# Moving a residual sum from GpSimd to TensorE, with the side stages placed anew

## The chip, the cores and the metric

One core of a Trainium2 chip runs the kernel. The metric is the device time in microseconds of one execution. The kernel before took 2161.1 us (median of three runs, 2159.59 to 2163.99).

## The reference

128 images of 64 tokens and one class token (L = 65), 64 channels. Tokens come from an input of 4 features by a matrix and a mean; then a layer norm, then a Mamba-like block: two more norms, an input projection, a causal convolution of 4 taps, silu, a selective scan with 48 states for each of 128 inner channels, a gate and an output projection. Its sum with its input, x1, goes through a norm and a mixing in the frequency domain, and the block returns x1 + out2. The whole is a residual sum, followed by a mixture of 8 small experts of which each token takes two. What the change touches is this part:

```python
x = x + y @ w_out                      # x1
...
out2 = ff @ fc2_w * bn2_s + bn2_b
return x + out2
...
h = h + _L0_attn_ref(_layernorm(h, axis=-1), ...)
```

So the sum wanted is H + x1 + bn2_b + ff·fc2, where H is the token embedding. The kernel keeps hx = H + x1 + bn2_b in SBUF and adds it later in PSUM, with the identity matrix, to the inverse transform.

## The kernel before, in words

The images go in 8 blocks of 16. A block's scan is 48 steps n, one for each state, over a tile of 128 partitions x 1024. In one step
- VectorE multiplies the du row in PSUM with B (line 1054, "ps<-ps,Bt"), and scans it (line 1063) into a buffer xs, of which there are two;
- ScalarE makes the factors a (line 807) and m (line 816), and keeps the scan's end (line 791);
- GpSimd makes wz = xs·C (line 563) and m·wz (line 570), over two buffers wz;
- TensorE adds both products up in PSUM (line 1089 is the helper that issues every matmul), and brings in du every third step.

Six of 48 steps (7, 15, ..., 47) do VectorE's share and GpSimd's on VectorE alone. Semaphores tie the engines: the scan of a step waits for a, and for GpSimd's wz of two steps earlier; wz waits for the scan and for TensorE's adding up of two steps earlier; m waits for TensorE's adding up of three steps earlier.

Everything else of a block, called side stages here, runs between these steps, for the block after (norms, convolution, softplus) and the block before (output projection, spectral mixing, experts). Nearly all of it goes through one pair of PSUM banks, `side`. The order is written out by hand in three lists, EARLY, PRE and LATE: each stage has a place t from 0 to 143, and each engine that has work of that name does it at place t, which is in step t // 3, at its start, middle or end (t mod 3). On ScalarE the start is ahead of a, the middle between a and m, the end behind m. On VectorE the start is between product and scan, middle and end behind the scan. On TensorE the start is behind the bringing in of du, the middle behind add_z (the adding up of m·wz of step n - 3), the end behind add_w (of wz of step n - 2). On GpSimd start and middle lie between its two products. Each engine goes through its list in order, so a stage that waits holds up all that stands behind it on its engine. After the last step the side stages of the last block run alone, in the order of the list.

The stages that the prediction speaks of: proj (TensorE: output projection and x0 into the side banks), x1 (ScalarE copies it out, line 766), hx (GpSimd adds H, line 550), hx_b (ScalarE adds the bias, line 762), turn (TensorE makes the tokens of a new block in the side banks), h_out (ScalarE copies them out), ln0, ln2, ln3, ln4 (norms, with _c, _s, _v, _r, _d for centre, square, variance, root and scale; _a adds a shift), v0 and v1 (TensorE, ahead of the softplus), v0_rnd and v1_rnd (VectorE, line 930), dsum (a scan of VectorE over delta, line 956), the spectral stages f, dft, mix, fc2 and idft, logits, hid (experts' hidden layer), route (VectorE, the choice of experts), pair_exp (ScalarE, line 778), pick and gate, acc (TensorE adds up the experts) and fin (ScalarE copies that out).

Of the kernel before, what the change touches and what calls it, by code (L numbers as in the profile page):

```python
# [29 lines left out]
ALU = mybir.AluOpType  # L30
ACT = mybir.ActivationFunctionType
# [14 lines left out]
Q = T // 4  # L46
# [13 lines left out]
EARLY = """yg:4 tail_U:3 tail_A:4 tail_dBu:5 tail_a:9 tail_ax:4 tail_x:4 tail_z:4 tail_y:12 yg_last:14 proj:17 x1:19  # L60
    hx:13 hx_b:22""".split()
PRE = """pads:20 turn:19 h_out:22 ln0_c:22 ln0_s:24 ln0_v:22 ln0_r:24 ln0_d:23 ln0_x:21 ln2_c:26 ln2_s:27 ln2_v:29
    ln2_r:28 ln2_d:29 ln2_a:29 res0:29 res0_t:31 res0_g:32 res1:35 res1_t:35 res1_g:34 cv0_a:37 cv0_b:37
    cv0_t:40 cv0_u:38 cv1_a:43 cv1_b:43 cv1_t:44 cv1_u:42 v0:45 v0_abs:46 v1:46 v1_abs:47 v_exp:47 v0_rnd:46
    v0_err:44 v0_log:46 v0_sum:46 v0_du:46 bc0:46 bc0_out:48 v1_rnd:46 v1_err:46 v1_log:46 v1_sum:47
    v1_du:47 bc1:51 bc1_out:51 dsum:51 d_last:58""".split()
LATE = """ln3_c:64 ln3_s:65 ln3_v:64 ln3_r:65 ln3_d:66 f0_a:68 f0_b:70 f0_out:70 dft0:71 dft0_out:72 mix0:72
    mix0_out:73 fc20:75 fc20_out:74 f1_a:77 f1_b:77 f1_out:77 dft1:79 dft1_out:79 mix1:81 mix1_out:82
    fc21:83 fc21_out:83 idft:85 hA:87 ln4_c:86 ln4_s:88 ln4_v:89 ln4_r:88 ln4_d:87 logits:92 logits_out:90
    hid0:92 hid0_out:93 route0:95 hid1:94 hid1_out:94 route1:95 hid2:95 hid2_out:96 route2:95 hid3:98  # L70
    hid3_out:96 route3:95 gelu0:96 pair_exp:96 route4:96 route5:96 comb0:100 comb0_out:102 comb1:100
    comb1_out:102 pick0:101 gate0:100 pick1:101 gate1:104 pick2:105 gate2:105 pick3:107 gate3:107 acc0_a:109
    acc0_b:112 fin0:117 hid4:117 hid4_out:120 hid5:119 hid5_out:121 hid6:123 hid6_out:124 hid7:125
    hid7_out:128 gelu1:131 pick4:129 gate4:130 pick5:132 gate5:132 pick6:133 gate6:132 pick7:134 gate7:133
    acc1_a:139 acc1_b:140 fin1:143 out_turn:143 out_out:143""".split()
# [29 lines left out]
def build(nc, x, packed, out):  # L105
    with ExitStack() as ctx:
# [399 lines left out]
        def _(pool):  # L506
# [41 lines left out]
            def hx_sum(b, p):  # L548
                pool.wait_ge(s["x1_ready"], b + 1)
                pool.tensor_tensor(hx[:, :], H[:, p, :], x1[:, :], ALU.add).then_inc(s["hx_ready"], 1)  # L550
# [977 lines left out]
```

## Time and profile before

| | us |
|---|---|
| median of three runs | 2161.1 |
| lowest and highest | 2159.59, 2163.99 |
| the profiled execution's own time | 2169.6 |
| its span in the trace | 2167.8 |
| VectorE busy | 1698.7 (78%) |
| GpSimd busy | 1675.3 (77%) |
| TensorE busy | 1484.7 (68%) |
| ScalarE busy | 1394.0 (64%) |

No engine is busy all the time. The mean granted TensorE clock is 0.713 of full speed. "Busy" of GpSimd and TensorE is rough; an idle time in brackets in a timeline is that of the engine just before the row, and what ended it.

### The profile page before, as it was taken

To read this page: it belongs to the slowest core of one execution; us is meant where nothing else is said; L and a number is where in the kernel's file an instruction comes from. 1 tells how busy PE (TensorE), PEld (TensorE's weight loads), DVE (VectorE), ACT (ScalarE), POOL (GpSimd) and SP (SyncE) were. 2 spreads that over 40 slices of the span, in tenths; PEclk is the share of its full clock that TensorE was granted. 3 is DMA by queue.
4 is the path that set the end of the run, shared out by engine and by line. 5 is a ranking of instruction groups with operands and counts; after the bars stand their busy time and mean duration, and the time that the engine had idled before them with its cause. 6 is when DMAs were issued, how large, how long until landed. Compare 5 with 4: busy or idle time off the path is not lost.

```text
span 2167.8 us, 32536 instructions
## 1 busy us (share of the span) xinstructions
PE 1484.7 (68%) x11694; PEld 688.2 (32%) x11694; DVE 1698.7 (78%) x1339; ACT 1394.0 (64%) x1809; POOL 1675.3 (77%) x789
## 2 busy tenths in 40 slices
PE   5375667587767677586675767766865866577775
PEld 3141124242433324242242423423232422133253
DVE  2588997879887887868978897888978789888802
ACT  3485557676486765867667764867657676567623
POOL 0489998968888687986889787886989878987810
PEclk8585558775786767776787867867687677667665
DMA  1725542434424442434424344243334343232200
GB/s 69 189 65 137 118 99 60 112 85 99 104 63 114 104 105 57 115 89 104 109 51 115 90 99 106 60 117 89 91 83 116 90 100 93 63 77 72 52 1 6
DMA packets 66846, 193.32 MB, mean 89 GB/s; under 512 B 14448, under 2 KB 22640, under 8 KB 66416
## 3 DMA queue, kind: packets, MB, share of 16 engines
q1 hardware_dynamic: 66672, 191.09, 35.2%
q8 instruction: 98, 1.61, 0.3%
q14 instruction: 76, 0.62, 0.1%
HBM read 172.96 MB, written 13.84 MB: 86 GB/s over the span
## 4 chain that ended last, share of the span: by engine, by line
PE 29%; DVE 24%; POOL 17%; ACT 14%; issue 13%; DMA 2%; DVEq 0%; POOLq 0%; SPq 0%; ACTq 0%
PE ps L1089 29%; POOL wz L563 9%; DVE xs L1063 9%; DVE ps L1054 6%; POOL m L570 5%; ACT m L816 3%; ACT a L807 2%; DVE ps L1063 2%; DVE ps L1073 1%; ACT L615 1%; DVE m L1076 1%; ACT ln L617 1%; ACT L816 1%; ACT ln L610 1%; DVE room L941 1%
## 5 line engine op out<-in xcount | busy, mean ns | idle before, releaser
L563 POOL TENSOR_TENSOR wz<-xs,Ct 128x1024 f32<-128x1024 f32 x336 | 746.0, 2220 | 258.6 <-DVE xs L1063 190.7
L1063 DVE TENSOR_TENSOR_SCAN xs<-a,ps 128x1024 f32<-128x1024 f32 x336 | 768.0, 2286 | 114.9 <-ACT a L807 62.2
L570 POOL TENSOR_TENSOR m<-m,wz 128x1024 f32<-128x1024 f32 x336 | 792.6, 2359 | 38.5 <-ACT m L816 8.6
L816 ACT ACTIVATE m<-dsum_t,eps_col,Ahalf 128x1024 f32<-128x1024 f32 x384 | 475.0, 1237 | 348.5 <-PE ps L1089 340.8
L1054 DVE TENSOR_TENSOR ps<-ps,Bt 128x1024 f32<-128x1024 f32 x384 | 472.7, 1231 | 80.3 <-PE ps L1089 64.5
L807 ACT ACTIVATE a<-delta_t,Aneg 128x1008 f32<-128x1008 f32 x384 | 431.2, 1123 | 10.4 <-DMA delta_t<-delta_scratch 10.4
L1089 PE MATMUL ps<-m,pack 128*32 128x256 f32 x3072 | 321.6, 510 | 90.7 <-POOL m L570 88.7
L1089 PE MATMUL ps<-wz,pack 128*32 128x256 f32 x2688 | 288.1, 512 | 134.8 <-POOL wz L563 134.6
L1089 PE MATMUL ps<-du,pack 32*128 32x512 f32 x512 | 213.5, 904 | 128.0 <-DVE ps L1054 99.0
L1089 PE MATMUL ps<-room,pack 128*32 128x260 f32 (+5 forms) x1050 | 240.6, 550 | 76.2 <-DVE room L894 36.0
L1089 PEld LDWEIGHTS ps<-m,pack 128*32 128x32 f32 x3072 | 84.1, 129 | 312.6 <-POOL m L570 173.8
L1089 PEld LDWEIGHTS ps<-room,pack 128*32 128x32 f32 (+4 forms) x1050 | 116.1, 209 | 211.3 <-issue 81.8
L1089 PEld LDWEIGHTS ps<-wz,pack 128*32 128x32 f32 x2688 | 77.0, 131 | 305.4 <-POOL wz L563 224.0
L1089 PEld LDWEIGHTS ps<-du,pack 32*128 32x128 f32 x512 | 55.8, 252 | 187.5 <-DVE ps L1054 129.2
L1063 DVE TENSOR_TENSOR_SCAN ps<-a,ps 128x1024 f32<-128x1024 f32 x48 | 110.2, 2296 | 5.2 <-ACT a L807 0.3
L791 ACT ACTIVATE x_end<-xs 128x16 f32<-128x16 f32 x336 | 72.8, 217 | 46.3 <-DVE xs L1063 46.2
L1089 PE MATMUL ps<-pack,room 65*128 65x66 f32 (+2 forms) x624 | 69.7, 266 | 24.4 <-ACT room L682 20.0
L1089 PE MATMUL ps<-room,pick 24*128 24x260 bf16 x128 | 36.6, 392 | 62.9 <-DVE room L941 56.5
L1073 DVE SCALAR_TENSOR_TENSOR ps<-m,ps 128x1024 f32<-128x1024 f32 x48 | 59.0, 1229 | 24.4 <-ACT m L816 22.4
L1089 PEld LDWEIGHTS ps<-pack,room 65*128 65x128 f32 (+2 forms) x624 | 65.1, 188 | 37.4 <-ACT room L682 25.1
L903 DVE TENSOR_TENSOR room<-ln,ps 128x520 f32<-128x520 f32 x16 | 11.1, 696 | 84.0 <-ACT ps L627 84.0
L1089 PE MATMUL ps<-ln,pack 128*128 128x260 f32 x128 | 42.4, 461 | 35.0 <-ACT ln L611 25.1
(190 smaller groups left out, 1635.1 us busy)
## 6 DMA issues: line engine op xcount, KB each, us to landing
delta_t<-delta_scratch SPq DMA_DIRECT2D x128, 520.0 KB, 4.7
dsum_t<-dsum_scratch SPq DMA_DIRECT2D x128, 520.0 KB, 6.4
Bt<-bc_scratch SPq DMA_DIRECT2D x24, 520.0 KB, 8.0
Ct<-bc_scratch SPq DMA_DIRECT2D x24, 520.0 KB, 8.0
room<-x_dram SPq DMA_DIRECT2D x16, 512.0 KB, 6.4
delta_scratch<-room SPq DMA_DIRECT2D x8, 520.0 KB, 6.2
dsum_scratch<-room SPq DMA_DIRECT2D x8, 520.0 KB, 5.5
bc_scratch<-room SPq DMA_DIRECT2D x8, 390.0 KB, 3.1
```

The source lines that it names most:

```text
L563: pool.tensor_tensor(img(wz[:, p, :], GRID), img(xs[:, p, :], GRID), head(Ct[:, ip, n % NG, :]), ALU.mult).then_inc(s["w_done"], 1)
L570: pool.tensor_tensor(m[:, n % 3, :], m[:, n % 3, :], wz[:, p, :], ALU.mult)\
L610: act.activation(two(ln_sq[:, :]), side[:, :, 0:Q], ACT.Square).then_inc(s[which + "_squared"], 1)
L615: act.preload_act_table_set(LOG_EXP)
L617: act.activation(two(ln_r[:, :]), side[:, :, 0:Q], ACT.Ln, bias=eps_col[:, eps:eps + 1])\
L791: act.activation(x_end[:, p, n, :], xs[:, n % 2, GRID - 1::GRID], ACT.Copy, scale=2.0)\
L807: act.activation(a[:, n % 2, :, 1:GRID], img(delta_t[:, g % 2, :])[:, :, 1:GRID], ACT.Exp, scale=Aneg[:, n:n + 1]).then_inc(s["a_ready"], 1)
L816: act.activation(img(m[:, n % 3, :], GRID), head(dsum_t[:, g % 2, :]), ACT.Tanh, scale=Ahalf[:, n:n + 1], bias=eps_col[:, 3:4]).then_inc(s ...
L1054: dve.tensor_tensor(img(flat(psX), GRID), img(flat(psDU), GRID), head(Bt[:, ip, n % NG, :]), ALU.mult)\
L1063: dve.tensor_tensor_scan(to, a[:, p, :, :].rearrange("p e l -> p (e l)"), flat(psX), 0.0, ALU.mult, ALU.add).then_inc(s["x_done"], 1)
L1073: dve.scalar_tensor_tensor(flat(psX), m[:, n % 3, :], 1.0, flat(psX), ALU.add, ALU.mult)\
L1089: return pe.matmul(o, lhsT, rhs, start=start, stop=stop, skip_group_check=True)
```

## The change

The sum H + x1 leaves GpSimd. TensorE adds H with the identity matrix onto the values that proj left in the side banks, after ScalarE has copied x1 out of them; ScalarE's hx_b then reads the two side banks with its bias instead of hx in SBUF. The stages that next write the side banks (turn in the steady state, ln3_c where the last block runs alone) wait for hx_shifted instead of x1_ready. The places of nearly all side stages are new; the order of names is the same.

```diff
--- before.py
+++ after.py
@@ -57,22 +57,22 @@
 
 
 
-EARLY = """yg:4 tail_U:3 tail_A:4 tail_dBu:5 tail_a:9 tail_ax:4 tail_x:4 tail_z:4 tail_y:12 yg_last:14 proj:17 x1:19
-    hx:13 hx_b:22""".split()
-PRE = """pads:20 turn:19 h_out:22 ln0_c:22 ln0_s:24 ln0_v:22 ln0_r:24 ln0_d:23 ln0_x:21 ln2_c:26 ln2_s:27 ln2_v:29
-    ln2_r:28 ln2_d:29 ln2_a:29 res0:29 res0_t:31 res0_g:32 res1:35 res1_t:35 res1_g:34 cv0_a:37 cv0_b:37
-    cv0_t:40 cv0_u:38 cv1_a:43 cv1_b:43 cv1_t:44 cv1_u:42 v0:45 v0_abs:46 v1:46 v1_abs:47 v_exp:47 v0_rnd:46
-    v0_err:44 v0_log:46 v0_sum:46 v0_du:46 bc0:46 bc0_out:48 v1_rnd:46 v1_err:46 v1_log:46 v1_sum:47
-    v1_du:47 bc1:51 bc1_out:51 dsum:51 d_last:58""".split()
-LATE = """ln3_c:64 ln3_s:65 ln3_v:64 ln3_r:65 ln3_d:66 f0_a:68 f0_b:70 f0_out:70 dft0:71 dft0_out:72 mix0:72
-    mix0_out:73 fc20:75 fc20_out:74 f1_a:77 f1_b:77 f1_out:77 dft1:79 dft1_out:79 mix1:81 mix1_out:82
-    fc21:83 fc21_out:83 idft:85 hA:87 ln4_c:86 ln4_s:88 ln4_v:89 ln4_r:88 ln4_d:87 logits:92 logits_out:90
-    hid0:92 hid0_out:93 route0:95 hid1:94 hid1_out:94 route1:95 hid2:95 hid2_out:96 route2:95 hid3:98
-    hid3_out:96 route3:95 gelu0:96 pair_exp:96 route4:96 route5:96 comb0:100 comb0_out:102 comb1:100
-    comb1_out:102 pick0:101 gate0:100 pick1:101 gate1:104 pick2:105 gate2:105 pick3:107 gate3:107 acc0_a:109
-    acc0_b:112 fin0:117 hid4:117 hid4_out:120 hid5:119 hid5_out:121 hid6:123 hid6_out:124 hid7:125
-    hid7_out:128 gelu1:131 pick4:129 gate4:130 pick5:132 gate5:132 pick6:133 gate6:132 pick7:134 gate7:133
-    acc1_a:139 acc1_b:140 fin1:143 out_turn:143 out_out:143""".split()
+EARLY = """yg:3 tail_U:1 tail_A:3 tail_dBu:4 tail_a:7 tail_ax:2 tail_x:3 tail_z:4 tail_y:10 yg_last:10 proj:14 x1:16
+    hx:17 hx_b:17""".split()
+PRE = """pads:21 turn:19 h_out:22 ln0_c:22 ln0_s:23 ln0_v:22 ln0_r:23 ln0_d:24 ln0_x:21 ln2_c:28 ln2_s:28 ln2_v:31
+    ln2_r:29 ln2_d:30 ln2_a:30 res0:33 res0_t:33 res0_g:32 res1:35 res1_t:37 res1_g:34 cv0_a:37 cv0_b:37
+    cv0_t:40 cv0_u:39 cv1_a:43 cv1_b:43 cv1_t:44 cv1_u:42 v0:46 v0_abs:46 v1:46 v1_abs:47 v_exp:48 v0_rnd:45
+    v0_err:44 v0_log:44 v0_sum:44 v0_du:44 bc0:46 bc0_out:48 v1_rnd:45 v1_err:44 v1_log:44 v1_sum:45
+    v1_du:47 bc1:49 bc1_out:50 dsum:55 d_last:54""".split()
+LATE = """ln3_c:63 ln3_s:64 ln3_v:64 ln3_r:65 ln3_d:66 f0_a:68 f0_b:68 f0_out:70 dft0:72 dft0_out:71 mix0:75
+    mix0_out:75 fc20:79 fc20_out:75 f1_a:79 f1_b:79 f1_out:77 dft1:80 dft1_out:81 mix1:82 mix1_out:84
+    fc21:83 fc21_out:85 idft:87 hA:88 ln4_c:88 ln4_s:90 ln4_v:89 ln4_r:90 ln4_d:90 logits:92 logits_out:92
+    hid0:92 hid0_out:94 route0:96 hid1:94 hid1_out:95 route1:96 hid2:94 hid2_out:96 route2:96 hid3:97
+    hid3_out:96 route3:96 gelu0:96 pair_exp:97 route4:96 route5:96 comb0:99 comb0_out:100 comb1:100
+    comb1_out:102 pick0:100 gate0:102 pick1:100 gate1:105 pick2:107 gate2:107 pick3:109 gate3:108 acc0_a:111
+    acc0_b:113 fin0:113 hid4:117 hid4_out:116 hid5:117 hid5_out:120 hid6:119 hid6_out:120 hid7:121
+    hid7_out:121 gelu1:128 pick4:128 gate4:128 pick5:130 gate5:128 pick6:131 gate6:134 pick7:136 gate7:135
+    acc1_a:139 acc1_b:143 fin1:143 out_turn:143 out_out:143""".split()
 TURNS = [(name, int(turn)) for name, turn in (entry.split(":") for entry in EARLY + PRE + LATE)]
 EARLY, PRE, LATE = ([entry.split(":")[0] for entry in stages] for stages in (EARLY, PRE, LATE))
 STAGES = EARLY + PRE + LATE
@@ -545,11 +545,7 @@
                                    a_last[:, :, :].rearrange("p (g n) e -> p g n e", n=NG), over_g(Ct, p), ALU.mult)\
                     .then_inc(s["tail_z"], 1)
 
-            def hx_sum(b, p):
-                pool.wait_ge(s["x1_ready"], b + 1)
-                pool.tensor_tensor(hx[:, :], H[:, p, :], x1[:, :], ALU.add).then_inc(s["hx_ready"], 1)
-
-            work |= dict(ln0_x=x0_scale, tail_ax=tail_ax, tail_x=tail_x, tail_z=tail_z, hx=hx_sum)
+            work |= dict(ln0_x=x0_scale, tail_ax=tail_ax, tail_x=tail_x, tail_z=tail_z)
 
             def iteration(i, ip, pre, post):
                 for n in range(DST):
@@ -759,7 +755,7 @@
 
             def hx_shift(b, p):
                 act.wait_ge(s["hx_ready"], b + 1)
-                act.activation(hx[:, :], hx[:, :], ACT.Identity, bias=w("bn2_b")).then_inc(s["hx_shifted"], 1)
+                act.activation(two(hx[:, :]), side[:, :, 0:Q], ACT.Identity, bias=w("bn2_b")).then_inc(s["hx_shifted"], 1)
 
             def x1_out(b, p):
                 act.wait_ge(s["proj_ready"], b + 1)
@@ -1111,7 +1107,7 @@
                 if not isinstance(b, int) or b >= 1:
                     pe.wait_ge(s["bc_copied"], b * NR)
                 if not isinstance(b, int) or b >= 2:
-                    pe.wait_ge(s["x1_ready"], b - 1)
+                    pe.wait_ge(s["hx_shifted"], b - 1)
                 xv = xin[:, :, :, :].rearrange("p k h (j f) -> p k (h j) f", f=NF)
                 for k in range(4):
                     for f in range(NF):
@@ -1144,7 +1140,7 @@
                 pe.wait_ge(s["dsum_set"], pre_blocks(b) * 16)
                 pe.wait_ge(s["du_moved"], pre_blocks(b) * 48)
                 pe.wait_ge(s["delta_kept"], pre_blocks(b) * 8)
-                pe.wait_ge(s["x1_ready"], b + 1)
+                pe.wait_ge(s["hx_shifted"], b + 1)
 
             ln("ln0", "pre", 0, lambda p: H[:, p, :], lambda b: pe.wait_ge(s["h_ready"], b + 1))
             ln("ln2", "pre", 1, lambda p: h1, lambda b: pe.wait_ge(s["pre_done"], b * 2 + 1))
@@ -1375,6 +1371,13 @@
                     last = mm(side[:, k, 0:Q], w("ident"), x0[:, p, k * Q:(k + 1) * Q], start=False)
                 last.then_inc(s["proj_ready"], 1)
 
+            def hx_sum(b, p):
+
+                pe.wait_ge(s["x1_ready"], b + 1)
+                for k in range(2):
+                    last = mm(side[:, k, 0:Q], w("ident"), H[:, p, k * Q:(k + 1) * Q], start=False)
+                last.then_inc(s["hx_ready"], 1)
+
             def idft(b, p):
                 pe.wait_ge(s["gmat_ready"], b * 2 + 2)
                 for e in range(HI):
@@ -1400,7 +1403,7 @@
                                         fin[:, e * L:(e + 1) * L], w("ident"))
                 last.then_inc(s["out_turned"], 1)
 
-            work |= dict(turn=turn, tail_U=tail_U, tail_y=tail_y, proj=proj, idft=idft, logits=logits,
+            work |= dict(turn=turn, tail_U=tail_U, tail_y=tail_y, proj=proj, hx=hx_sum, idft=idft, logits=logits,
                          out_turn=out_turn)
 
             def add_up(n, rhs):
```

## Rows read from the trace of the kernel before

**Rows 1.** Page, part 1: engine, busy us (share of the span), instructions.
```profile
PE 1484.7 (68%) x11694; PEld 688.2 (32%) x11694; DVE 1698.7 (78%) x1339; ACT 1394.0 (64%) x1809; POOL 1675.3 (77%) x789
```

**Rows 2.** Busy time by stretch: one full block; last iteration; what follows.
```profile
557.00:814.30 257.30, 180.95 (x1443) 83.69 (x1445) 210.55 (x165) 173.50 (x226) 210.91 (x98) 0.73 0.39 98
1827.60:2050.80 223.20, 155.67 (x1280) 62.02 (x1280) 195.60 (x148) 144.21 (x180) 189.72 (x86) 0.67 0.29 70
2050.80:2167.80 117.00, 72.44 (x578) 48.75 (x574) 22.75 (x43) 35.88 (x49) 14.40 (x8) 0.65 0.02 5
```

**Rows 3.** Longest waits, whole span: engine, line, releaser: total, times, longest, us.
```profile
DVE room L903 <- ACT ps L627: 84.0, 16, 29.4
...
POOL hx L550 <- ACT x L766: 22.7, 8, 8.8
```

**Rows 4.** Instructions touching the tile hx: ns min/median/max, first and last start.
```profile
L1089 PE MATMUL ps<-hx,pack x32: 382/383/743, 459.2 to 2108.2; 128*128 128x260 f32 x32
...
L550 POOL TENSOR_TENSOR hx<-H,x x8: 1286/1302/1310, 336.3 to 2080.6; 128x520 f32<-128x520 f32 x8
...
L762 ACT ACTIVATE hx<-hx,pack x8: 711/712/727, 339.6 to 2082.0; 128x520 f32<-128x520 f32 x8
```

**Rows 5.** Timeline of TensorE around step 6 of one block: start us, us.
```profile
582.92 1.08 PE L1089 MATMUL ps<-wz,pack 128*32 128x256 f32 x8 [1.04 <-POOL wz L563]
...
583.94 3.70 PE L1089 MATMUL ps<-yg,w_out_half 32*64 32x260 f32 x32
...
587.57 1.14 PE L1089 MATMUL ps<-x,pack 128*128 128x260 f32 x4
...
588.64 1.13 PE L1089 MATMUL ps<-du,pack 32*128 32x512 f32 x4
...
590.27 7.73 PE L1089 MATMUL ps<-tokd,room 128*128 128x128 f32 x32
```

**Rows 6.** Timeline of GpSimd, same stretch.
```profile
589.43 1.31 POOL L550 TENSOR_TENSOR hx<-H,x 128x520 f32<-128x520 f32 x1 [2.00 <-ACT x L766]
...
598.74 2.18 POOL L563 TENSOR_TENSOR wz<-xs,Ct 128x1024 f32<-128x1024 f32 x1 [1.10 <-PE ps L1089]
```

**Rows 7.** Timeline of VectorE, same stretch.
```profile
578.50 2.29 DVE L1063 TENSOR_TENSOR_SCAN xs<-a,ps 128x1024 f32<-128x1024 f32 x1 [2.20 <-POOL wz L563]
...
580.92 2.00 DVE L985 TENSOR_TENSOR yg<-y_last,gate 128x16 f32<-128x16 f32 x1
...
589.82 1.23 DVE L1054 TENSOR_TENSOR ps<-ps,Bt 128x1024 f32<-128x1024 f32 x1 [3.37 <-PE ps L1089]
```

**Rows 8.** Timeline of VectorE, next block: steps 9, 15, 29, 32, 38.
```profile
870.35 0.76 DVE L889 SCALAR_TENSOR_TENSOR ln<-ln,pack,ps 128x520 f32<-128x520 f32 x1 [0.45 <-ACT ps L627]
...
899.47 0.77 DVE L930 TENSOR_SCALAR room<-room 128x520 f32<-128x520 f32 x2 [2.94 <-ACT room L732]
...
976.86 0.69 DVE L903 TENSOR_TENSOR room<-ln,ps 128x520 f32<-128x520 f32 x1 [3.91 <-ACT ps L627]
...
998.40 2.29 DVE L1063 TENSOR_TENSOR_SCAN xs<-a,ps 128x1024 f32<-128x1024 f32 x1 [0.35 <-DVE room L1037]
...
1023.95 2.29 DVE L1063 TENSOR_TENSOR_SCAN xs<-a,ps 128x1024 f32<-128x1024 f32 x1 [1.47 <-ACT a L807]
```

**Rows 9.** Timeline of ScalarE, that next block: steps 9, 32, 37.
```profile
866.45 1.13 ACT L807 ACTIVATE a<-delta_t,Aneg 128x1008 f32<-128x1008 f32 x1
...
994.07 0.22 ACT L778 ACTIVATE room<-room 65x16 f32<-65x16 f32 x1 [0.21 <-DVE room L1020]
...
1021.53 1.24 ACT L816 ACTIVATE m<-dsum_t,eps_col,Ahalf 128x1024 f32<-128x1024 f32 x1 [4.16 <-PE ps L1089]
```

**Rows 10.** Timeline of TensorE, that next block: step 15, the gated sums.
```profile
893.05 1.08 PE L1089 MATMUL ps<-m,pack 128*32 128x256 f32 x8
...
1014.84 5.10 PE L1089 MATMUL ps<-room,pack 128*128 128x260 f32 x16
...
1056.32 3.77 PE L1089 MATMUL ps<-room,pack 128*128 128x260 f32 x16
```

## The prediction

> **What bounds the kernel now.** I read the busy times first [rows 1]. VectorE and GpSimd are both busy 77 to 78% of the span and no engine is near full, so the kernel is bound by waits between engines that take turns. The stretches come next [rows 2]: a full block lasts 257.3 us (the five others lie at 253 to 254, by the same division), of which VectorE and GpSimd are busy 210.6 and 210.9. Nothing can bring a block under some 211 us as long as these two keep their work; the other 43 us are waits, and only those can be won or lost. The last iteration has no new block to prepare (223.2 us), and 117.0 us follow in which the last block's side stages run alone, with VectorE at 22.75 us of work.
>
> Then I asked who waits [rows 3]. GpSimd waits 22.7 us for ScalarE's x1 ahead of the sum that the change removes: 8 times, 2.8 us each. VectorE waits 84.0 us for the roots of the late norms. The last view is the order of time in one block. It shows that a wait is worth little by itself: the engines meet again soon, behind the next side stage that has a long chain.
>
> **The sum that moves.** It costs GpSimd 1.30 us a block [rows 4] and 2.00 us of waiting in the block shown [rows 6], together 3.3. Adding x0 in the side banks with the identity is the same work as the new sum and takes 1.14 us [rows 5] (four matmul records; 0.38 each at the median where hx is added [rows 4]). ScalarE's bias pass took 0.71 [rows 4]; from PSUM I take the 0.60 of the plain copy of x1 as one end and 0.71 as the other, which is nothing beside the rest. TensorE gets 1.14 x 8 = 9 us more, VectorE nothing.
>
> Is GpSimd's 3.3 us on the path? After the removed sum it does m·wz, wz and m·wz again, and then waits 1.10 us for TensorE all the same [rows 6], which is held by turn for 7.73 us [rows 5]. So 3.3 us earlier becomes a longer wait at that place, and the block moves only as far as turn moves.
>
> **Where turn starts.** Now TensorE adds wz of step 3 (582.92), then proj (583.94), the sum of x0 (587.57, ends 588.71), du for step 6 (588.64 to 589.77), and turn at 590.27 [rows 5]; VectorE stands 3.37 us for that du [rows 7]. The new places put proj at 14 (was 17), the end of step 4 and so one step of GpSimd earlier, behind the adding up of step 2. GpSimd had step 2's wz ready at about 578.4, which ended VectorE's wait of 2.20 us [rows 7]. The last column of yg, now at 10, falls inside the 2.00 us that the same instruction took [rows 7], and is there by 578.5 too: tail_y is at 10 and tail_z is no later, since the three tail products are only shuffled around one wz. So: add 578.4 to 579.5; proj and x0 4.8 us, to 584.3; two adds at 1.08 each to 586.4 (x1 is copied out meanwhile); the new sum 1.14, to 587.5; du to 588.7. VectorE's step 6 starts at 588.7 instead of 589.8, and turn, behind hx_b (0.7) and one add, 1.0 us earlier at best. Term: **-1.1 us**. The new wait, hx on TensorE for x1, is covered by these two adds; behind it stand du and turn, for which VectorE and ScalarE's h_out wait.
>
> **What the other places give back.** From turn to the softplus runs one chain through the side banks. ln2's square now comes behind a of step 9, 1.13 us [rows 9]; its root behind m, which the variance covers. Term: **+1.1 us** on the chain. VectorE pays less, as products slip into its waits ahead of ln0_d (place 24) and ln2_d (0.45 us of wait [rows 8]). v0 goes from 45 to 46, behind an add of 1.08 us [rows 10] (0.64 at the fast clock), with about half of it met by the products before: **+0.6 us**, between 0 and 1.1. This chain ends in VectorE's wait of 2.94 us for the exponential [rows 8]. v0_rnd now stands ahead of the scan of step 15, so that one scan, 2.3 us, comes behind the wait rather than before it. I cost it at nothing, because GpSimd's eight softplus operations and its queue behind them set the pace there, and dsum leaves the same place (51 to 55) to give VectorE back its wait for them; if that cover were thin it would cost up to 2.3. ln3_c at 63 is ahead of an add of 1.08 and its square ahead of m: **-0.9 us**, between 0 and -1.1; the bound is the store of dsum, which ends later by the move of dsum and is waited for there.
>
> On SP's queue, dsum's store waits four places longer, and the loads of B and C stand behind it; all of them are due 20 steps later. bc1_out is a place earlier. Nothing there.
>
> In the late part ln4_d leaves place 87, where it holds VectorE 3.91 us ahead of a scan [rows 8], for 90. Its inputs (idft, hA, ln4_c, ln4_s) each move by one or two places too, so the norm itself is not done sooner. VectorE runs ahead by some 2.5 us and is stopped at the next meeting point, the choice of experts: pair_exp, at 994.07 [rows 9], is now behind a of step 32 (1.13), and hid0_out to hid3_out keep their chain behind logits_out. The scan of step 32 (998.40 [rows 8]) comes within half a microsecond of where it was: **0**, between -2.5 and +1.0.
>
> **The experts' sum** is the least certain. acc0_a moves from 109 to 111 and acc0_b to 113; fin0 from 117 to 113 stands ahead of a of step 38, and hid4_out ahead of a of step 39. Now TensorE needs 5.10 us for acc0_a, m of step 37 waits 4.16 us for the adds behind it [rows 10, 9], and VectorE's scan of step 38 1.47 us for a [rows 8]. I take **0**, between -0.4 and +1.5. The upper end: acc0_a starts 1.6 us later (gate3 is later by as much) and acc0_b (1.1) and fin0 (0.4) are in front of a, less VectorE's 1.5 of extra work before it. The lower end holds if acc0_a runs as at 1056.32, where the same 16 records took 3.77 us [rows 10]: the difference is TensorE's level, 1.2 or 2.4 GHz (a full block has 0.73 of the latter on the mean [rows 2]).
>
> The Trainium skill ("TensorE: Matmul & The Clock Gate", HAM oscillation) says that a TensorE that idles between bursts falls back to the low clock, and that work issued closer together stays at the high one. By that rule, bunching pick0 and pick1 at 100 with waits between them would leave acc0_a low, and the block would take the upper end, 1.5 us longer, 10 us in all. Rows 10 show both levels for the same work, so they bear the rule out in part; I give this case its own chance below.
>
> **Sum.** -1.1 + 1.1 + 0.6 - 0.9 = -0.3 us a block. It counts in six full iterations and the last: -2.1. In the part that runs alone ln3_c now waits for hx_b: 1.14 + 0.6 + 1.1 in a row against 1.31 + 0.71 and little else, +0.7 once. Total -1.4 on the profiled execution's 2169.6, so 2168.2; that execution is 8.5 us over the median of the runs, which makes **2160 us**. About 0.2%, 4.3 us, is what a measurement here can tell from no change. With the bounds of the middle terms (1 us a block either way) this case alone reaches from 2152 to 2168.
>
> **Rivals.**
> *Faster:* VectorE is the bound of a block more than the side chains are. Then the waits taken from it (3.37 us at step 6, 3.91 at step 29) stay won. For it: VectorE is the busiest engine, and the new places take it out of the longest wait. Against: both gains end at a meeting point (turn, pair_exp). At -2.5 us a block: -17.5 + 0.7 on 2169.6, less 8.5: 2144 us.
> *Slower:* ScalarE becomes the gate at steps 37 to 39. The place is fin0 and hid4_out ahead of a: VectorE's scan waits for a, GpSimd for the scan, all 7 times. At +1.5 a block, +10.5 + 0.7: 2172 us. It decides as soon as acc0_b ends more than 1 us after m of step 37 could start. For it: m waits 4.16 us there already [rows 9]. Against: GpSimd no longer waits for adds behind acc0_a, as step 34's add now goes first.
> *The change does nothing:* both sum and places off the path; it is inside the first case, at 2161.
>
> **Chances.** The forecast's case 0.44 (of it 0.14 faster by over 0.2%, 0.20 within, 0.10 slower), the faster rival 0.30, the slower 0.26. Together faster 0.44, same 0.20, slower 0.36. The range takes in both rivals with a few microseconds beyond, for their own sizes: 2140 to 2177.
>
> **What would show it.** Right: no hx row on GpSimd; the wait of rows 7 at step 6 down by about 1 us and not 3; GpSimd's wait ahead of wz of step 6 longer, about 3 us instead of 1.1; turn 1 us earlier after the block's start; the wait for the exponential still there, now between product and scan of step 15 and 2 us longer; no wait at ln4_d ahead of step 29's scan and a new one at pair_exp; full blocks of 252 to 255 us. Wrong: blocks under 251 us (VectorE was the bound), or over 255 with a wait of the scans of steps 38 and 39 for a of over 2.5 us (ScalarE is), or ln3_c waiting for the store of dsum.

## The result, and the profile of the changed kernel

| | before | changed |
|---|---|---|
| median of four runs, us | 2160.43 | 2130.26 |
| lowest and highest, us | 2159.59, 2163.99 | 2127.12, 2134.42 |
| the profiled execution's own time, us | 2169.6 | 2127.12 |
| its span in the trace, us | 2167.8 | 2125.3 |
| mean granted TensorE clock | 0.713 | 0.733 |

The changed kernel is faster by 1.4%: the ratio is 0.9858 (95% interval 0.9833 to 0.9883), some 30 us. The forecast was 2160 us, and the range ended at 2140. The two profiled executions lie 42.5 us apart, since that of before was 9 us over its median and this one 3 us under. So the shifts inside a block below, taken from these two traces, add up to somewhat more than the medians show.

Page, parts 1 and 2 (engine, busy us and share of the span; the clock in tenths of full speed in 40 slices):

```profile
PE 1450.6 (68%) x11726; PEld 673.1 (32%) x11726; DVE 1702.1 (80%) x1339; ACT 1395.7 (66%) x1809; POOL 1663.6 (78%) x781
...
PEclk8585558786787767786787866868787877567776
```

Against [rows 1], TensorE has 32 instructions more and is busy 34 us **less**. More work in less time points to work at a higher granted clock. VectorE's work is the same, so what it lost are waits. Below, "level" is short for that clock: 0.50 in a row is 1.2 GHz, the low level, and 1.00 is 2.4 GHz, the high one. Stretches (us, busy time of TensorE, its weight loads, VectorE, ScalarE, GpSimd, then the granted clock): one full block, the last iteration, what follows.

```profile
799.90:1049.30 249.40, 179.50 (x1486) 85.54 (x1479) 211.66 (x164) 175.35 (x227) 207.91 (x96) 0.75 0.36 91
1790.70:2009.70 219.00, 152.04 (x1299) 60.29 (x1297) 195.23 (x148) 146.19 (x183) 188.42 (x85) 0.70 0.29 72
2009.70:2125.30 115.60, 71.00 (x576) 47.90 (x576) 22.73 (x43) 35.84 (x49) 13.09 (x7) 0.70 0.03 6
```

Read beside [rows 2]: the six full blocks last 248.3 us on the mean (244.0 to 251.7) where they lasted 254.0, the last iteration is 4.2 us shorter, what follows 1.4.

The tile hx (duration ns min/median/max, first and last start) answers to [rows 4]: no row on GpSimd, and ScalarE reads PSUM in 693 ns where 711 and 600 were the two ends.

```profile
L1085 PE MATMUL ps<-hx,pack x32: 382/383/438, 449.3 to 2068.0; 128*128 128x260 f32 x32
L758 ACT ACTIVATE hx<-ps,pack x8: 693/693/694, 329.2 to 2040.6; 128x520 f32<-128x520 f32 x8
```

Timeline of TensorE around step 6 (start, duration, us), to be held against [rows 5]:

```profile
822.70 0.64 PE L1085 MATMUL ps<-wz,pack 128*32 128x256 f32 x8 [0.39 <-POOL wz L559]
823.27 1.98 PE L1085 MATMUL ps<-yg,w_out_half 32*64 32x260 f32 x32
825.18 1.15 PE L1085 MATMUL ps<-x,pack 128*128 128x260 f32 x4
826.26 0.64 PE L1085 MATMUL ps<-m,pack 128*32 128x256 f32 x8
827.29 0.64 PE L1085 MATMUL ps<-wz,pack 128*32 128x256 f32 x8 [0.39 <-POOL wz L559]
827.86 1.15 PE L1085 MATMUL ps<-H,pack 128*128 128x260 f32 x4
828.93 1.13 PE L1085 MATMUL ps<-du,pack 32*128 32x512 f32 x4
...
830.56 7.73 PE L1085 MATMUL ps<-tokd,room 128*128 128x128 f32 x32
```

The order is the one that was forecast: an add, proj, x0, two adds, the new sum, du, an add, turn. The durations are not. The same 32 records of proj take 1.98 us and not 3.70, the adds 0.64 and not 1.08. From the start of proj to that of turn it is 7.3 us; the prediction's working has 9.8.

VectorE in the same block (steps 5 and 6, 15, 31) answers to [rows 7, 8], GpSimd at the second wz of step 6 to [rows 6]:

```profile
820.89 1.81 DVE L981 TENSOR_TENSOR yg<-y_last,gate 128x16 f32<-128x16 f32 x1
...
830.11 1.23 DVE L1050 TENSOR_TENSOR ps<-ps,Bt 128x1024 f32<-128x1024 f32 x1 [0.23 <-PE ps L1085]
...
883.88 0.77 DVE L926 TENSOR_SCALAR room<-room 128x520 f32<-128x520 f32 x2 [4.81 <-ACT room L728]
884.57 2.29 DVE L1059 TENSOR_TENSOR_SCAN ps<-a,ps 128x1024 f32<-128x1024 f32 x1
...
975.04 0.17 DVE L1021 TENSOR_SCALAR room<-room 65x16 f32<-65x16 f32 x1 [3.91 <-ACT room L774]
```

```profile
839.03 2.17 POOL L559 TENSOR_TENSOR wz<-xs,Ct 128x1024 f32<-128x1024 f32 x1 [0.20 <-PE ps L1085]
```

VectorE's wait for du is down from 3.37 us to 0.23, not by 1. The wait for the exponential is between product and scan and 1.9 us longer, as forecast. The longest wait of the late part moved from ln4_d to pair_exp at the same 3.91 us, as forecast. GpSimd's wait behind turn is 0.20 us and not 3.

**Where in a block the time goes.** The rows of all six full blocks, each as time after the block's first VectorE product, averaged; the last column is the shift against the kernel before, which a term of the prediction can be read against.

| event | before | changed | shift |
|---|---|---|---|
| proj starts | 26.90 | 22.62 | -4.28 |
| x1 is out | 32.34 | 26.38 | -5.97 |
| turn starts | 33.27 | 29.61 | -3.66 |
| ln2's square ends | 52.36 | 49.72 | -2.64 |
| ln2 done (ln2_a) | 59.03 | 57.41 | -1.62 |
| exponential of the softplus ends | 85.74 | 82.91 | -2.83 |
| ln3 done | 122.00 | 118.39 | -3.61 |
| first half of mix out | 136.29 | 132.09 | -4.20 |
| second half of mix out | 150.99 | 144.15 | -6.85 |
| hA out | 156.71 | 149.87 | -6.84 |
| product of step 33 | 185.59 | 178.87 | -6.72 |
| product of step 36 | 198.74 | 191.32 | -7.42 |
| product of step 44 | 232.72 | 228.12 | -4.59 |
| product of step 47 | 245.95 | 239.96 | -5.99 |

Two places stand out: the 3.7 us at turn, and the 2.6 us between the two halves of mix (mix0 and mix1 below).

### The profile page after: what moved, and what is told of

Its sections match the earlier page's. It is cut to its first block, busy times and chain, and to the rows that moved or that the text cites. A ratio compares the mean times of both kernels' runs of the same rounds, so it can differ in the third digit from the quotient of the medians.

```text
span 2125.3 us, 32599 instructions
## 1 busy us (share of the span) xinstructions
PE 1450.6 (68%) x11726; PEld 673.1 (32%) x11726; DVE 1702.1 (80%) x1339; ACT 1395.7 (66%) x1809; POOL 1663.6 (78%) x781
## 3 DMA queue, kind: packets, MB, share of 16 engines
q8 instruction: 99, 1.62, 0.3%
## 4 chain that ended last, share of the span: by engine, by line
PE 27%; POOL 22%; DVE 19%; issue 17%; ACT 12%; DMA 1%; POOLq 1%; DVEq 0%; SPq 0%; ACTq 0%
PE ps L1085 27%; POOL wz L559 12%; DVE xs L1059 8%; POOL m L566 6%; DVE ps L1050 4%; ACT a L803 2%; ACT m L812 2%; DVE ps L1059 2%; ACT L611 1%; POOL room L372 1%; DVE ps L1069 1%; DVE m L1072 1%; POOL room L377 1%; ACT ln L613 1%; POOL room L381 1%
## 5 line engine op out<-in xcount | busy, mean ns | idle before, releaser
L559 POOL TENSOR_TENSOR wz<-xs,Ct 128x1024 f32<-128x1024 f32 x336 | 731.7, 2178 | 247.0 <-DVE xs L1059 220.8
L566 POOL TENSOR_TENSOR m<-m,wz 128x1024 f32<-128x1024 f32 x336 | 806.5, 2400 | 35.9 <-ACT m L812 4.5
L1085 PE MATMUL ps<-du,pack 32*128 32x512 f32 x512 | 200.1, 862 | 135.6 <-DVE ps L1050 107.9
L1085 PE MATMUL ps<-room,pack 128*32 128x260 f32 (+5 forms) x1050 | 229.9, 534 | 71.9 <-DVE room L890 28.4
L1085 PEld LDWEIGHTS ps<-room,pack 128*32 128x32 f32 (+4 forms) x1050 | 108.5, 197 | 193.4 <-issue 61.1
L1085 PEld LDWEIGHTS ps<-wz,pack 128*32 128x32 f32 x2688 | 72.3, 128 | 245.2 <-POOL wz L559 159.3
L1085 PE MATMUL ps<-ln,pack 128*128 128x260 f32 x128 | 47.1, 502 | 46.2 <-ACT ln L603 25.8
L1085 PE MATMUL ps<-pack,room 65*128 65x66 f32 (+2 forms) x624 | 64.8, 255 | 14.5 <-DVE room L899 8.7
L1085 PEld LDWEIGHTS ps<-pack,room 65*128 65x128 f32 (+2 forms) x624 | 60.7, 178 | 30.5 <-ACT room L678 13.9
L747 ACT ACTIVATE room<-ps,pack 128x520 f32<-128x520 f32 x64 | 43.8, 689 | 38.6 <-PE ps L1085 38.2
```

The source lines that it names most:

```text
L559: pool.tensor_tensor(img(wz[:, p, :], GRID), img(xs[:, p, :], GRID), head(Ct[:, ip, n % NG, :]), ALU.mult).then_inc(s["w_done"], 1)
L566: pool.tensor_tensor(m[:, n % 3, :], m[:, n % 3, :], wz[:, p, :], ALU.mult)\
L747: act.activation(two(hid[:, r % 4, :]), pair(r + 1, final(b))[:, :, 0:Q], ACT.Identity, bias=w("b1")[:, r % 4:r % 4 + 1]).then_inc(s["hid_ ...
L1085: return pe.matmul(o, lhsT, rhs, start=start, stop=stop, skip_group_check=True)
```

## The experiments

The theory that came out of these rows: the sum is worth nothing; the new places win partly by order, and partly by leaving TensorE at 2.4 GHz where a chain runs through it. The rivals: the sum's 3.3 us of GpSimd are the gain; or the gain is order alone, and the clock only follows.

### The sum or the places

The changed kernel with the old places, hx and hx_b at 19:

```diff
-... yg_last:10 proj:14 x1:16 hx:17 hx_b:17
+... yg_last:14 proj:17 x1:19 hx:19 hx_b:19
 (PRE and LATE as before)
```

> TensorE does the sum, all places as before, only hx and hx_b at 19. Theory A (TensorE's level: the gain of the change comes from chains of matmuls that now run at the fast level, through the places): the sum alone gives little, -1 to +1 us a block, 2153 to 2170 us. Theory B (GpSimd's 3.3 us a block are on the path): -2 to -3 us a block, 2140 to 2147 us. Theory C (the order of the places alone, each stage being due at a better time whatever the level): as A here.

Measured: 2160.51 us, ratio 0.9982 (0.9958 to 1.0006). Turn starts 1.38 us later than before, since it now stands behind x1, the sum and hx_b; the second half of mix is out 0.20 us earlier. The sum alone gives nothing that can be told from no change (its ten runs lie between 2146.51 and 2170.14, and the interval leaves room for a gain of 0.4%). The trace does not isolate the sum, however: the kernel is 0.6 us late at ln3 and 1.0 late at the first half of mix, and makes that up between the two halves of mix, where its mean granted clock is 0.88 and that of before 0.78. What settles the sum is the last run of this section.

The kernel before with the new places, and with its own sum on GpSimd at 17 and hx_b at 20:

```diff
-... proj:17 x1:19 hx:13 hx_b:22
+... proj:14 x1:16 hx:17 hx_b:20   (all other places new)
```

> All new places, but GpSimd keeps the sum (hx at 17 on GpSimd, hx_b at 20 on ScalarE). A and C: most of the gain stays, 2130 to 2142 us; turn starts as early as in the changed kernel or 1.1 us earlier, and proj takes 2.0 us. B: at most a third of the gain, 2150 us or more.

Measured: 2177.93 us, ratio 1.0076 (1.0047 to 1.0105): slower. Turn starts 3.8 us earlier, but h_out ends where it did (-0.02): the late sum makes hx_b late, and h_out stands behind hx_b on ScalarE. So this kernel tests a late sum and not the places. The same with the sum at GpSimd's place 13:

```diff
-... hx:17 hx_b:20
+... hx:13 hx_b:20
```

> All new places, GpSimd keeps the sum, but at 13 (between its products of step 4, where x1 is now ready) and hx_b at 20. The run before it (sum at 17) took back the whole gain between turn and h_out, because hx_b stood behind a late sum and held h_out. If only that mattered, this one has h_out 3 to 4 us earlier than the kernel before and the time is within 1 us a block of the changed kernel: 2130 to 2140 us. If GpSimd's 1.3 us themselves are on the path now, 2140 to 2150 us.

Measured: 2130.97 us, ratio 0.9867 (0.9840 to 0.9894), the changed kernel's time. h_out ends 3.79 us earlier. With GpSimd doing the sum as before, the new places bring the whole gain, and the second half of mix is out 6.96 us earlier where the changed kernel has 6.85. The sum's move is neither needed nor in the way.

### Which places

EARLY new, PRE and LATE old:

```diff
 EARLY new (with the sum on TensorE)
-PRE new, LATE new
+PRE old, LATE old
```

> The changed kernel with the old lists PRE and LATE. A: proj runs at the fast level (2.0 us instead of 3.6) since it follows the tail's matmuls closer, and turn starts 3 to 4 us earlier; what is kept at the end of a block is 2 to 3 us, 2138 to 2148 us. C: turn earlier by the 1.1 us that the order gives; 2150 to 2156 us.

Measured: 2146.21 us, ratio 0.9924 (0.9894 to 0.9953): half of the gain. Turn is 3.68 us earlier, as in the changed kernel, and all of it is still there at ln3 (-3.71) and at the second half of mix (-3.61). EARLY and PRE new, LATE old:

```diff
 EARLY new, PRE new
-LATE new
+LATE old
```

> The changed kernel with the old list LATE. From e3 to this one: 0 to -1 us a block (the prediction had +0.6 on the chain to the softplus and -0.9 at ln3). From this one to the changed kernel, the share of LATE: A and C both 2 to 3 us a block, 2143 to 2150 us here; A has it in the second half of the spectral stages, with mix1 at 2.1 us in the changed kernel and 3.9 us here.

Measured: 2134.45 us, ratio 0.9869 (0.9841 to 0.9897). EARLY and LATE new, PRE old:

```diff
 EARLY new, LATE new
-PRE new
+PRE old
```

> The changed kernel with the old list PRE alone. If PRE's gain of some 12 us was the level of TensorE in the spectral stages, it depends on how these lie, and with LATE new there may be little of it: 2128 to 2136 us. If PRE's places are better as an order, 2138 to 2144 us. Its chain to the exponential should be 1.1 us a block ahead of the changed kernel's either way.

Measured: 2132.61 us, ratio 0.9847 (0.9820 to 0.9873). So PRE's places and LATE's places each bring the second half of the gain, and together they bring no more than either. Two gains of order would be expected to add up; one cause that both set off would not. Two timelines of TensorE (second half of the mixing, the same block) show such a cause: first with LATE old and PRE old (e3), then with LATE old and PRE new (e4).

```profile
943.25 2.79 PE L1085 MATMUL ps<-pack,room 65*128 65x66 f32 x16 [1.17 <-ACT room L678]
945.97 1.08 PE L1085 MATMUL ps<-wz,pack 128*32 128x256 f32 x8
946.98 2.08 PE L1085 MATMUL ps<-du,pack 32*128 32x512 f32 x4
948.99 1.25 PE L1085 MATMUL ps<-room,pack 128*128 128x264 f32 x2
950.03 1.09 PE L1085 MATMUL ps<-room,negWi 128*128 128x264 f32 x2
950.91 1.97 PE L1085 MATMUL ps<-room,pack 128*128 128x264 f32 x4
```

```profile
939.79 2.00 PE L1085 MATMUL ps<-pack,room 65*128 65x66 f32 x16 [1.17 <-ACT room L678]
941.72 0.64 PE L1085 MATMUL ps<-wz,pack 128*32 128x256 f32 x8
942.28 1.13 PE L1085 MATMUL ps<-du,pack 32*128 32x512 f32 x4
943.34 0.72 PE L1085 MATMUL ps<-room,pack 128*128 128x264 f32 x2
943.91 0.62 PE L1085 MATMUL ps<-room,negWi 128*128 128x264 f32 x2
944.36 1.07 PE L1085 MATMUL ps<-room,pack 128*128 128x264 f32 x4
```

The same stages stand in the same order behind the same wait of 1.17 us. In the first, dft1 to the end of mix1 takes 9.6 us; in the second 5.6. Only the level differs: the windows of the two have a granted clock of 0.50 and of 1.00 (columns as above).

```profile
945.00:950.00 5.00, 5.00 (x19) 2.39 (x19) 3.04 (x2) 2.88 (x4) 4.92 (x3) 0.50 0.16 44
```

```profile
940.00:945.00 5.00, 5.00 (x35) 3.52 (x35) 4.76 (x4) 3.76 (x5) 4.83 (x3) 1.00 0.07 9
```

The matmuls of mix1 (eight records) run in 3.89 us wholly at the low level and in 2.09 wholly at the high one. Of six full blocks mix1 is wholly at the high level in 1 in the kernel before, 1 in e3, 3 in e4, 4 in the changed kernel, whose mean is 2.52 us where that of before is 3.40.

Mix1 by itself does not explain e11: there it is wholly high in only 1 block of six (mean 3.27 us), and yet its second half of mix is out 7.70 us earlier. The whole stretch through the spectral stages has to be read. Means of six blocks:

| | before | e3 | e4 | e11 | changed |
|---|---|---|---|---|---|
| ln3 done to second half of mix out, us | 29.00 | 29.10 | 26.48 | 25.77 | 25.76 |
| granted clock in it | 0.76 | 0.75 | 0.84 | 0.87 | 0.87 |

So e11 has the gain spread over both halves, at a level between the two. And at equal level the order is worth nothing here. The stretch from the first half of mix to the second, in two neighbouring blocks of the kernel before, in e11 and in the changed kernel:

```profile
950.01:965.53 15.52, 14.35 (x102) 8.73 (x102) 10.55 (x7) 9.66 (x14) 13.57 (x6) 0.70 0.31 75
1203.44:1214.95 11.51, 10.34 (x106) 6.60 (x102) 8.99 (x6) 9.66 (x14) 10.70 (x5) 1.00 0.14 35
678.46:691.57 13.11, 11.25 (x90) 7.19 (x86) 11.31 (x8) 9.57 (x14) 12.23 (x6) 0.87 0.49 112
933.60:945.11 11.51, 9.65 (x90) 6.08 (x86) 8.26 (x5) 9.56 (x14) 9.45 (x5) 1.00 0.23 63
```

At a granted clock of 1.00 the old order needs 11.51 us and the new one 11.51. The gap just ahead does not tell the levels apart: in before, e3 and e4 the wait ahead of dft1 is 1.17 us in all 18 blocks, with no other idle time of TensorE in the 10 us before it, and mix1 then takes anything from 2.09 to 3.89 us.

### The level alone, at proj

If it is the level, it must be to be had without any new place. TensorE idles 1.0 to 1.4 us ahead of each add before proj in the kernel before, as the adds follow GpSimd's products. Here zeros are added there: a new stage issues matmuls with zero weights into the open accumulator of y, so nothing of the result changes.

```diff
-... tail_z:4 tail_y:12 yg_last:14 proj:17
+... tail_z:4 fillA:11 tail_y:12 fillB:13 fillC:14 fillD:16 yg_last:14 proj:17
...
+def fill(count):
+    def stage(b, p):
+        for k in range(0 if final(b) else count):
+            mm(psY4[0:24, k % 4, :], w("fold")[:, 32:56], w("w_res")[:, 0:QM], start=False, stop=False)
+    return stage
```

With four such matmuls at each of the four places (none in the last block's part that runs alone), all else as before:

> The kernel before, with four matmuls that add zeros put into each of TensorE's gaps ahead of proj (behind places 11, 13, 14 and 16). Theory A (the level): proj takes 2.0 instead of 3.6 us, turn starts about 1.5 us earlier, 2148 to 2156 us. Theory C (order alone): proj is no sooner done or the filler delays it, 2161 to 2168 us.

Measured: 2146.70 us, ratio 0.9934 (0.9909 to 0.9959). Turn starts 2.19 us earlier with no stage moved. The same with one matmul at each place, meant as the control that has the stages but too little work to matter:

```diff
-    work[name] = fill(4)
+    work[name] = fill(1)
```

> Control for the filler: the kernel before with one matmul of zeros in each of the four gaps instead of four, so that TensorE still idles 0.8 us and more between bursts. A (the level follows how little TensorE idles ahead of proj): proj stays at 3 to 3.6 us and the time at 2156 to 2162 us. If the filler had helped by anything else (its mere presence, code or queues), the gain of four would be here too, 2145 to 2150 us.

Measured: 2147.75 us, ratio 0.9931 (0.9900 to 0.9962). As a control it failed: one matmul in each gap does what four do. It is no evidence against the level, because proj is at the high level here too. So no run has the zeros without the level, and that the time comes from the level rests on the durations of the matmuls themselves. The rows of proj's matmuls (ns min/median/max) in the kernel before, in the changed one, and in this one:

```profile
L1089 PE MATMUL ps<-yg,w_out_half x256: 377/636/692, 330.4 to 2077.9; 32*64 32x260 f32 x128
```

```profile
L1085 PE MATMUL ps<-yg,w_out_half x256: 377/378/689, 323.9 to 2036.9; 32*64 32x260 f32 x128
```

```profile
L1089 PE MATMUL ps<-yg,w_out_half x256: 377/378/691, 329.4 to 2051.0; 32*64 32x260 f32 x128
```

### The order alone, at proj

The changed kernel with proj back at 17 and x1, hx and hx_b at 19:

```diff
-... proj:14 x1:16 hx:17 hx_b:17
+... proj:17 x1:19 hx:19 hx_b:19
```

> The changed kernel with proj at 17, x1 at 19, hx and hx_b at 19. Both theories: turn starts later. A: proj stands behind adds with gaps again and takes 3 us or more; turn 3.5 to 5 us later than in the changed kernel, 2150 to 2165 us. C: 1.1 us (the order's worth in the prediction), 2136 to 2142 us.

Measured: 2173.17 us, ratio 1.0060 (1.0043 to 1.0077). All is lost, and more. And with four zero matmuls at each of 13, 14 and 16, so that proj has its late place and the high level:

```diff
-... proj:17
+... fillB:13 fillC:14 fillD:16 ... proj:17
```

> The changed kernel with proj back at 17 (x1, hx, hx_b at 19), which took 2173 us, and four matmuls of zeros behind 13, 14 and 16. If the level of TensorE at proj is a share of its own, proj falls from 2.9 to 2.0 us and turn by 1 to 2 us: 2160 to 2167 us; what is then left to the changed kernel, 30 us or more, is the place of proj alone (4 us a block). If the place mattered only through the level, the time comes near 2131 us.

Measured: 2172.95 us, ratio 1.0044 (1.0020 to 1.0067). Proj takes 1.98 us in every block, yet turn starts at 34.95 us, 5.3 later than in the changed kernel and only 0.4 earlier than in e7, since proj itself starts 1.0 us later behind the zeros. So with the sum on TensorE the place of proj (and of x1, the sum and hx_b behind it) is worth some 5 us, and the level cannot make up for it: turn then stands behind proj, x1's copy, the sum and hx_b in a row. The rival "order alone" has this part right.

### The level alone, in the mixing

EARLY new, the rest old, and six zero matmuls at each of 64, 70 and 78:

```diff
-... ln3_c:64 ... f0_b:70 ... f1_b:77 f1_out:77
+... ln3_c:64 fillE:64 ... f0_b:70 fillF:70 ... f1_b:77 fillG:78 f1_out:77
```

> The run with EARLY new and PRE and LATE old (2146.2 us), with six matmuls that add zeros at each of places 64, 70 and 78, in TensorE's gaps ahead of the spectral stages. A: dft1 and mix1 run at the fast level (2.0 and 2.1 us instead of 2.7 and 3.6), 2 us a block, 2130 to 2138 us, so that PRE's share was the level and no order. C: the filler is only in the way, 2146 to 2155 us.

Measured: 2126.15 us, ratio 0.9856 (0.9823 to 0.9889), 20 us under the same places without fill. Mix1 takes 2.09 us or less in all six blocks, and its second half is out 6.42 us earlier, where the changed kernel has 6.85. Without the fill at 64, which stands ahead of ln3's root, and four matmuls at each of 70 and 78:

```diff
-... ln3_c:64 fillE:64 ln3_s:65
+... ln3_c:64 ln3_s:65
...
-    work[name] = fill(6)
+    work[name] = fill(4)
```

> EARLY new, PRE and LATE old, four matmuls of zeros at 70 and 78 only, not at 64, where six of them held up the root of ln3 by 1 us. If that was a cost of the filler itself, this one is faster than with all three: 2116 to 2124 us; if the filler at 64 is what lifts the level for the rest, 2128 us or more.

Measured: 2109.83 us (2109.48 to 2110.38), ratio 0.9746 (0.9707 to 0.9786). This is 20 us faster than the changed kernel, and faster than was expected. The second half of mix is out 9.13 us earlier. Two things changed at once against e8, the place 64 and the count; between the halves of mix the granted clock is 1.00 in both, and the stretch takes 12.98 us with six zero matmuls and 12.11 with four, against 11.51 in a block at 1.00 without any. And the kernel before, no place moved and the sum on GpSimd, with four zero matmuls at each of 11, 13, 14, 16, 70 and 78:

```diff
-... tail_z:4 tail_y:12 yg_last:14 ... f0_b:70 ... f1_b:77 f1_out:77
+... tail_z:4 fillA:11 tail_y:12 fillB:13 fillC:14 fillD:16 yg_last:14 ... f0_b:70 fillF:70 ... f1_b:77 fillG:78 f1_out:77
```

> The kernel before in all its places, with four matmuls of zeros in the gaps ahead of proj and at 70 and 78. The level alone, with no new place and the sum on GpSimd: 2.2 us a block at turn (as before) and 1.5 to 3 more in the spectral stages: 2125 to 2138 us. If the level needs the new places too, 2145 us as with the first four fillers alone.

Measured: 2110.88 us, ratio 0.9771 (0.9720 to 0.9821); the two cannot be told apart. TensorE at step 6, and in the second half of mix, of this kernel:

```profile
818.92 1.89 PE L1089 MATMUL ps<-pack 128*24 128x256 f32 x8
...
823.60 1.98 PE L1089 MATMUL ps<-yg,w_out_half 32*64 32x260 f32 x32
...
828.21 7.74 PE L1089 MATMUL ps<-tokd,room 128*128 128x128 f32 x32
...
936.08 0.72 PE L1089 MATMUL ps<-room,pack 128*128 128x264 f32 x2
936.64 0.62 PE L1089 MATMUL ps<-room,negWi 128*128 128x264 f32 x2
937.10 1.07 PE L1089 MATMUL ps<-room,pack 128*128 128x264 f32 x4
```

The first row is the zeros. Ahead of proj they take TensorE 1.89 us a time, in which it would mostly have been idle. In the mixing they are not free, as the 0.6 us above (12.11 against 11.51) show; there the level gives back more than they cost: mix0 and mix1 are at 2.09 us in all six blocks, and from ln3 to the second half of mix it is 23.19 us, with 29.00 before.

### Where zeros cost

The changed kernel with six at each of 64, 70 and 79:

```diff
-... ln3_c:63 ... f0_b:68 ... f1_b:79
+... fillE:64 ... fillF:70 ... fillG:79
```

> The changed kernel with six matmuls of zeros at 64, 70 and 79. A: what is left of the slow level in its first spectral half (mix0 at 3.4 us, dft0 at 2.4) goes, 1 us a block: 2119 to 2127 us. C: in the way only, 2130 us or more.

Measured: 2157.49 us, ratio 0.9967 (0.9948 to 0.9986), a miss: 27 us slower than without. Mix1 is at 2.09 us in all six blocks, but ln3 is done 1.6 us later than in the changed kernel, the second half of mix 2.5, and the product of step 47 comes 3.3 us later. Between the halves of mix the granted clock is 1.00, but with six zero matmuls the stretch takes 13.16 us, where the changed kernel has 12.06 on the mean. TensorE's first gated sum of experts takes 5.10 us in all six blocks (4.70 on the mean in the changed one, with one block at 2.76). The kernel of e8 with six more at 105 and at 107, ahead of that sum:

```diff
-... pick2:105 gate2:105 pick3:107 gate3:107
+... pick2:105 fillH:105 gate2:105 pick3:107 fillI:107 gate3:107
```

> EARLY new, PRE and LATE old, zeros at 64, 70 and 78 as before, and also at 105 and 107, where TensorE waits for the gates ahead of acc0_a (5.10 us at the slow level). A: acc0_a falls towards 3.1 us, and the wait of step 38's scan for a (2.3 us in the changed kernel) goes: 1 us a block below the same kernel without these two, 2117 to 2123 us. C: 2126 us or more.

Measured: 2159.01 us, ratio 0.9987 (0.9966 to 1.0009), 33 us slower than e8. TensorE in the same block as above, at the gates:

```profile
996.10 4.89 PE L1085 MATMUL ps<-pack 128*24 128x256 f32 x11
...
1002.56 2.77 PE L1085 MATMUL ps<-pack 128*24 128x256 f32 x12
...
1006.88 2.75 PE L1085 MATMUL ps<-room,pack 128*128 128x260 f32 x16
```

The gated sum takes 2.75 or 2.76 us in all six blocks, as wanted. But the product of step 36 comes 6.0 us later than in e8, since the zeros stand in the chain from pick to gate to sum. Of all profiled executions this one has the highest mean clock, 0.757, and the time is that of the kernel before.

## Why the prediction was wrong

**What bounds the kernel** was read rightly: no engine, but meeting points between them. VectorE's work stayed the same, GpSimd's too but for the sum, and the block became shorter by their waits.

**The sum that moves**: right. GpSimd's 3.3 us are not on the path, shown by e5 (all of the gain without the move); e1 agrees, but with a level of its own in the mixing. The working that said so has one wrong row: GpSimd's wait behind turn is 0.20 us and not 3, because turn itself came earlier by as much.

**Where turn starts** is the first of two steps that failed. The path was right: proj starts 4.28 us earlier, and 583.94 - 579.5 = 4.4 had been worked out. The term after it was mis-sized, -3.66 us in place of -1.1. I took proj and x0 at 4.8 us and two adds at 1.08 each from [rows 5], where proj and the adds are at the low level (x0's 1.14 us is not: it is 1.15 in the changed kernel). They measured 3.1 and 0.64: 1.7 + 0.9 = 2.6 us, which is the difference. The stretch shows the level. Of before, the 6 us that end at proj; of the changed kernel, the 5.4 us ahead of its add and proj, and the 4.3 us of these themselves:

```profile
578.00:584.00 6.00, 3.24 (x28) 0.67 (x29) 5.46 (x4) 3.82 (x6) 5.84 (x4) 0.50 0.00 0
```

```profile
817.00:822.40 5.40, 4.07 (x176) 2.73 (x176) 4.69 (x4) 1.18 (x4) 5.40 (x3) 0.50 0.03 6
822.40:826.70 4.30, 4.00 (x52) 2.11 (x52) 4.16 (x4) 2.71 (x4) 4.22 (x3) 0.98 0.02 4
```

Before, TensorE sat idle in 2.8 of the 6.0 us, in gaps of over 1 us, and the granted clock was 1.2 GHz. In the changed kernel the tail's matmuls and two adds came nearly without a gap, idle 1.3 of 5.4 us; these were themselves still at 0.50, and proj behind them found 2.4 GHz. So of the 3.7 us I count 1.1 to order and 2.6 to the level. The split is worked out from durations; that the level by itself moves turn is shown by e6 and e9 (2.0 to 2.2 us with no place moved), and that proj's place is worth much by itself by e13.

**The chain behind turn**: +1.7 was forecast for ln2 and v0. The fair comparison is with e3, which has the old places of PRE behind the same turn and has gained 4.3 us at the exponential where the changed kernel has 2.8: +1.5, near the forecast. Against the kernel before only 0.8 us of the 3.66 are gone. The split was not as told: ln2 gives back 2.0 (1.0 for the square, as forecast, and 1.0 for the shift, which VectorE now does one place later), and part of it returns ahead of the exponential. **ln3** at -0.9, between 0 and -1.1: measured -0.8 from the exponential to ln3. No wait for the store of dsum shows ahead of it.

**The late part** is the second step that failed. It was put at 0, between -2.5 and +1.0, and measured -3.1 (from ln3 to the product of step 33). What I had followed, ln4_d and pair_exp, went as told and is worth nothing. The gain is in a stretch that I hadn't costed because its order hardly changes, the second half of the mixing. Its matmuls are the same and run at the high level more often (granted clock 0.87 from ln3 to the second half of mix, 0.76 before), shown by e3 against e4 and supplied by hand in e8, e14 and e15.

**The experts' sum** at 0, between -0.4 and +1.5: +1.4 between the products of steps 36 and 47, inside, near the slower end. The gated sums have both levels as before (2.75 to 5.10 us).

**Sum**: -0.3 us a block forecast, -5.7 measured in the profiled executions. The two terms that failed are off by 2.6 and 3.1 us; what the other terms are off by nearly cancels. The faster rival named neither: it had VectorE's waits "stay won", and at 2144 us it is still 14 us too slow. Of what would make the prediction wrong, "blocks under 251 us" came on the mean (248.3), with the reason beside it, VectorE as the bound, not borne out: the work that shrank is TensorE's.

**The rule on the clock.** The trace of before had both levels of the same work in [rows 10], and of the adds too (1.08 and 0.64). The Trainium skill ("TensorE: Matmul & The Clock Gate", HAM oscillation) says that TensorE drops to the low clock when it idles between bursts and stays at the high one if work is issued closer together; the runs here agree with both halves at proj (0.50 across gaps of over 1 us, 0.98 behind closely spaced work, and e6 and e9). In the mixing they bear it out only in part: there one and the same gap of 1.17 us stands before both levels, and with zeros in the gap the level is high in all six blocks (e14 and e15). I used it at one place only, the experts, and only for a loss. It should have been asked of every chain through TensorE: what stands just ahead of proj, of turn, of mix, before and after the change? By rows at the high level the turn term would have been -3.7, and the forecast 18 us lower (2.6 x 7).

**What stays open.** What decides the level in the mixing isn't settled. The same gap of 1.17 us precedes both levels, within the kernel before as between e3 and e4, and in e1 and e9, where every block runs the same instructions, mix1 is high in one block and low in the next. So e4 shows that the places of PRE, 60 us ahead of the mixing, go with more blocks at the high level, not by what; how far that part of the gain is luck of when a block comes is open too. Nor is it settled how much of the 42.5 us between the two traces belongs to this cause and how much to the spread of the level from one execution to the next; the medians have 30. And other places of the zeros than these were not tried, so 2110 us is not shown to be the end.

## What to carry to other kernels

Where several engines take turns, a TensorE stage has two prices (proj 3.70 or 1.98 us, mix 3.89 or 2.09). The idle time ahead of it matters for which one it pays, as closing the gaps showed, but does not settle it: behind the same 1.17 us both occurred. List the long chains through TensorE, read the granted clock of each one's stretch, and cost a moved stage at both levels, for a gain as well as for a loss. A few matmuls of zeros in such a gap are a cheap test of it, and here a better change than the one under study. They belong where TensorE would idle; where they stand ahead of a stage that others wait for, their own time counts. Four of them cost 0.6 us in the mixing and paid; six at each of three places in e10 did not.

## What the hardware showed that I had not expected

- One small matmul (two records, 24 columns of weights) in each of four gaps of about 1 us held proj at 2.4 GHz: 1.98 us at the median of six blocks where it was 3.69.
- The mean clock says little. e12 has 0.757 and takes 2159 us, e14 has 0.718 and takes 2110; what counts is the level in the few stretches on the path.
- Turn takes 7.70 to 7.74 us in every kernel shown here. In the kernel before, 10 us around it have the granted clock 1.00 and weight loads busy for 8.6:

```profile
590.00:600.00 10.00, 10.00 (x60) 8.63 (x52) 7.07 (x7) 4.62 (x6) 8.82 (x5) 1.00 0.00 1
```

- Adding one more wait behind x1 in the side banks (e1) costs 1.4 us at turn and still nothing in the end: the meeting points up to ln3 took up 0.8 of it, and a higher level between the halves of mix made up the rest in the traced execution.
